# One bank for two running sums, a ring of four banks, the gate's Silu taken from its bank, and six places for the groups' rows

**Profiler page.** One profiled execution on the slowest core, in us unless ns is written; L12 is line 12 of the kernel. 1 busy time (PEld: TensorE's weight loads), 2 busy tenths in 40 slices (PEclk: granted clock), 3 DMA queues, 4 the chain that ended last, 5 costly groups with the idle time before them and its releaser, 6 DMA issues. The chain is left out here.

```text
span 2846.3 us, 39313 instructions
## 1 busy us (share of the span) xinstructions
PE 2362.6 (83%) x12716; PEld 1915.7 (67%) x12716; DVE 1900.5 (67%) x3947; ACT 1605.1 (56%) x3625; POOL 1749.4 (61%) x1988
## 2 busy tenths in 40 slices
PE   7999997798979858798989876989797776666798
PEld 5888886586769755686768755877697642122698
DVE  4333235679577765878378666786678678879466
ACT  4555666576646655666466664666565555443253
POOL 1111123398659874898369854995499748768356
PEclk8999999899979978999999888999999778878899
DMA  4436223222312232232213132231321233313142
GB/s 157 189 127 229 97 80 126 83 94 76 107 59 94 68 119 86 71 114 65 94 61 112 49 129 83 61 122 55 107 93 42 74 112 102 85 45 98 38 144 101
DMA packets 123896, 273.80 MB, mean 96 GB/s; under 512 B 9213, under 2 KB 64125, under 8 KB 114092
## 3 DMA queue, kind: packets, MB, share of 16 engines
q1 hardware_dynamic: 120108, 263.37, 28.5%
q0 software_dynamic: 3584, 7.92, 0.7%
HBM read 215.93 MB, written 58.48 MB: 96 GB/s over the span
## 5 line engine op out<-in xcount | busy, mean ns | idle before, releaser
L1957 POOL TENSOR_TENSOR sb_sc<-sb_bc,sb_du 128x512 f32<-128x512 f32 x512 | 666.1, 1307 | 111.3 <-issue 48.2
L1970 POOL TENSOR_TENSOR sb_ya<-sb_ya,sb_sc 128x512 f32<-128x512 f32 x384 | 497.4, 1296 | 46.7 <-DVE sb_sc L1228 46.7
L657 PE MATMUL ps<-sb_w,sb_fa 128*128 128x256 f32 x2048 | 491.5, 383 | 5.2 <-ACT sb_fa L1572 3.5
L657 PEld LDWEIGHTS ps<-sb_w,sb_fa 128*128 128x128 f32 x2048 | 375.8, 193 | 49.5 <-issue 3.8
L1694 ACT ACTIVATE ps<-sb_dl,sb_aneg 128x512 f32<-128x512 f32 x512 | 350.0, 687 | 99.4 <-DVE sb_sc L1228 90.2
L1216 DVE TENSOR_TENSOR_SCAN ps<-ps,sb_hl,sb_sc 128x512 f32<-128x512 f32 x240 | 307.1, 1283 | 71.4 <-ACT ps L1694 64.7
L1216 DVE TENSOR_TENSOR_SCAN ps<-ps,sb_sc 128x512 f32<-128x512 f32 x240 | 293.0, 1224 | 76.2 <-ACT ps L1694 73.3
L1228 DVE TENSOR_TENSOR sb_sc<-ps,sb_bc 128x512 f32<-128x512 f32 x480 | 321.9, 671 | 0.0
L1572 ACT ACTIVATE sb_fa<-ps,sb_b1n 128x256 f32<-128x256 f32 x512 | 211.1, 464 | 152.4 <-PE ps L441 152.3
L802 PE MATMUL ps<-sb_sc,sb_pack 128*128 128x512 f32 x256 | 161.2, 735 | 96.8 <-DVE sb_sc L1228 86.6
L1842 POOL TENSOR_SCALAR sb_g_rs<-sb_g_ss 128x2 f32<-128x2 f32 x148 | 30.6, 207 | 309.7 <-ACT sb_g3xh L1460 94.5
(11 more groups left out here) (388 smaller groups left out, 6254.3 us busy)
## 6 DMA issues: line engine op xcount, KB each, us to landing
sb_bc<-b_and_c SPq DMA_DIRECT2D x128, 512.0 KB, 5.2
sb_w<-w_parts SPq DMA_DIRECT2D x15, 2048.0 KB, 7.7
sb_wq<-w_qkv_parts SPq DMA_DIRECT2D x15, 1536.0 KB
sb_w<-in_w SPq DMA_DIRECT2D x16, 1024.0 KB
sb_raw<-in_mw SPq DMA_DIRECT2D x16, 1024.0 KB, 8.8
gate_z<-sb_xin SPq DMA_DIRECT2D x30, 256.0 KB, 2.1
sb_zt<-gate_z SPq DMA_DIRECT2D x30, 256.0 KB, 5.5
expert_in<-sb_bb SPq DMA_DIRECT2D x5, 1032.0 KB, 13.3
```

The source lines that it names most:

```text
L657: ins = pe.matmul(acc[:, v * D:(v + 1) * D], fa[i % 3][:, h * 256 + v * 128:h * 256 + (v + 1) * 128], w2[:, 2 * f + h, :], start=(f == 0 a ...
L1957: p.tensor_tensor(db[m % RING], bc[:, i % 3, 0, :], dus[u][:, c, :], ALU.mult).then_inc(S("bm"), 1)
L1970: p.tensor_tensor(yas[u][:, c, :], yas[u][:, c, :], db[m % RING], ALU.add).then_inc(S("ad"), 1)
```

**Old kernel.**

| | us |
|---|---|
| median of three runs | 2859.62 |
| the three runs | 2863.69, 2845.04, 2859.62 |
| the profiled execution, its own time | 2847.63 |
| its span | 2846.3 |

**Reference program.**

```
x = x + ln(encoder(ln(x)))   # 4 layers; linear attention, then a feed-forward of 256 -> 1024 -> 256
x = x + ln(lora_mix(ln(x)))  # 8 gated adapters of rank 16 and a base product
x = x + ln(mamba(ln(x)))     # below
x = x + ln(experts(ln(x)))   # 8 experts, each row to its best one, at most 320 rows each

# linear attention, one head                      # mamba, one sequence of 512 rows, 512 channels, 16 states
qp, kp = elu(q) + 1, elu(k) + 1                   xin, z = split(x @ W_in)
kv   = sum over the rows of kp * v                xc = silu(conv4(xin))
ksum = sum over the rows of kp                    h[t] = h[t-1] * exp(delta * A) + delta * xc * B
out  = (qp . kv) / (qp . ksum)                    y = sum over states of h * C + xc * D ; y * silu(z)
```

**Patch.**

1. `kv_ps` and `acc_ps` are now one bank, and bank 4 joins the ring, which has four. A layer's first `key_sums` waits until the last group of the layer before has been taken out of the accumulator (`xf`), and its first `feed_down` waits until the key-value sums have been taken (`kvm`). `key_sums` of group 0 moves behind the keys of group 1 (`KS_FIRST`). From unit 6 on, one bank and three of the ring are held, which again leaves one.
2. ACT takes the Silu of z straight from its bank, in the unit's input part, where it copied it. The Silus of the output part are gone (30 of `zt`, 2 of `xin`), and DVE's multiplication waits for the load of `zt` itself.
3. The rows of the groups lie in six places taken in turn over batches, `(4b + g) % 6`, for four fixed ones; `hT` and `hL` have two places each for four, and `high_parts` waits for the readers of two turns back.
4. Idle matmuls: 7 ahead of the transposes of the mix for g 0 to 2 of every batch (none before), 6 for g 3 (4), 1 ahead of `tr2` of g 2 in every layer (none), and 20 + 10 behind the last unit (28 + 16).
5. Planned times: `K_ACT` 1.37 to 2.77 puts the copy to `hT` of a later group ahead of the second half's keys on ACT; small moves in `LOAD`, `PRE[0]`, `UNIT[7]`, `DELAY[0]`, `X_ACT[1]` and others. Many constants only get a name.

```diff
-        ring = Banks(banks[0:3])
-        acc_ps, kv_ps = banks[3], banks[4]
+        ring = Banks(banks[0:3] + banks[4:5])
+        acc_ps = kv_ps = banks[3]
...
-                        yield keys_at(b, l, g, 0) + K_SUM + 1.2 * t
+                        yield (lay(b, l, BASE_A[kind(b, l)][g] + KS_FIRST) if g == 0 else keys_at(b, l, g, 0) + K_SUM) + 1.2 * t
...
+                        if g == 0 and t == 0 and k:
+                            pe.wait_ge(S("xf"), k)
...
+                            if g == 0:
+                                pe.wait_ge(S("kvm"), b * L + l + 1)
...
-                        copy(xin[c % 2][:, 0:512], where["wz", m][:]).then_inc(S("zi"), 1)
+                        e.activation(xin[c % 2][:, 0:512], where["wz", m][:], ACT.Silu).then_inc(S("zi"), 1)
...
-                        if u == NU - 1 and c >= 2:
-                            yield P - 8.9
-                            e.wait_ge(S("zi"), q + 1)
-                            e.activation(gate(u, c), gate(u, c), ACT.Silu).then_inc(S("zs"), 1)
-                            continue
-                        yield P + (-10.0, -9.0, 2.5, 3.2)[c]
-                        e.wait_ge(S(f"d_z{c % 2}"), 32 * u + 16 * (c // 2) + 16)
-                        e.activation(zt[c % 2][:], zt[c % 2][:], ACT.Silu).then_inc(S("zs"), 1)
...
-                        v.wait_ge(S("zs"), q + 1)
+                        if u == NU - 1 and c >= 2:
+                            v.wait_ge(S("zi"), q + 1)
+                        else:
+                            v.wait_ge(S(f"d_z{c % 2}"), 32 * u + 16 * (c // 2) + 16)
...
+        at = lambda b, g: (4 * b + g) % NX
+        turn = lambda b, l, g, up: 8 * (b * L + l) + 4 * up + g
...
+                    n = turn(b, l, g, which == "tr3")
+                    if n >= NH:
+
+                        last, up, i = (n - NH) // 8, (n - NH) // 4 % 2, (n - NH) % 4
+                        if up:
+                            e.wait_ge(S("w1"), 16 * last + 4 * i + 4)
+                        else:
+                            e.wait_ge(S("q"), 4 * last + i + 1)
+                            e.wait_ge(S("kv"), 8 * last + 2 * i + 2)
...
-K_ACT = 1.37
+K_ACT = 2.77
...
+KS_FIRST = 21.95
...
-WARM_TR2 = (0, 0, 0, 0)
+WARM_TR2 = (0, 0, 1, 0)
...
-WARM_MIX = (0, 0, 0, 0)
-WARM_MIX3 = (4, 0, 0, 0)
+WARM_MIX = (7, 0, 0, 0)
+WARM_MIX3 = (6, 0, 0, 0)
...
-WARM_END = (18, 18, 20, 6, 28, 16)
+WARM_END = (18, 18, 20, 6, 20, 10)
```

More of the change, by code:

```diff
@@ L63 @@
 AHEAD_AT = (0.0, 24.52, 24.66, 28.43, 30.57, 34.37, 37.28, 40.35, 43.84)
-LOAD = 10.49
+LOAD = 11.19
 TAIL = (-21.92, -11.51, 3.8, 25.73)
@@ L343, in tail, with turned @@
             return ENC[b] + (L * LAYER + TAIL[g] + TAILS * off) * SLOW[b]
+        def turned(b, l, g, up):
+            n = turn(b, l, g, up) % NH
+            return hT[n], hL[n]
         def up_at(b, l, g, f):
@@ L428, in transposes, with idle @@
                 return ins
-            def idle(n, bank=None):
-                o = bank[:, 0:128] if bank is not None else kv_ps[:, 272:400]
+            def idle(n, bank):
                 for _ in range(n):
-                    pe.matmul(o, C["ident"][:], C["ident"][:], start=True, stop=True, skip_group_check=True)
+                    pe.matmul(bank[:, 0:128], C["ident"][:], C["ident"][:], start=True, stop=True, skip_group_check=True)
             by_k = [(0, 0), (1, 0), (0, 1), (1, 1)]
@@ L497, in features @@
                     loaded = which == "tr1" and b and l == 0
-                    ins = transposes(bank, xh[g], by_k, freed,
+                    ins = transposes(bank, xh[at(b, g)], by_k, freed,
                                      ((f"d_x{g}", loads(b, 2)) if loaded else (f"lna_g{g}", j + 1),),
@@ L510, in queries @@
                     where["q", k] = bank
-                    idle(WARM_Q[g])
                     if freed:
@@ L541, in keys_values @@
                         for kk in range(2):
-                            mm3(bank[:], [x[:, kk, t * 128:(t + 1) * 128] for x in (hT[g], hL[g])],
+                            mm3(bank[:], [x[:, kk, t * 128:(t + 1) * 128] for x in turned(b, l, g, 0)],
                                 [wq[:, h, kk, D:3 * D] for h in range(2)], kk == 0, False)
@@ L577, in attend @@
                         for c in range(2):
-                            ins = pe.matmul(bank[:, c * 136:(c + 1) * 136], xh[g][:, t, c * 128:(c + 1) * 128],
+                            ins = pe.matmul(bank[:, c * 136:(c + 1) * 136], xh[at(b, g)][:, t, c * 128:(c + 1) * 128],
                                             kvm[:, c, :], start=True, stop=True)
@@ L588, in attended @@
                     where["tr2", k] = bank
-                    ins = transposes(bank, xh[g], by_t, freed, (("an", 2 * k + 2),), spare=WARM_TR2[g])
+                    ins = transposes(bank, xh[at(b, g)], by_t, freed, (("an", 2 * k + 2),), spare=WARM_TR2[g])
                     ins.then_inc(S("tr2"), 1)
@@ L598, in project @@
                     where["wo", k] = bank
-                    idle(WARM_WO[g])
                     if freed:
@@ L668, in mix @@
                     where["trg", r] = bank
-                    ins = transposes(bank, xh[g], by_t, freed, ((f"lna_g{g}", j + 1),), spare=spare[0])
+                    ins = transposes(bank, xh[at(b, g)], by_t, freed, ((f"lna_g{g}", j + 1),), spare=spare[0])
                     ins.then_inc(S("trg"), 1)
@@ L783, in steps @@
                             pe.wait_ge(S("xf"), 4 * NB * L)
-                            held = [kv_ps, acc_ps]
-                            for n in range(2):
+                            held = [acc_ps]
+                            for n in range(3):
                                 bank, freed = ring.take()
@@ L1043, in queries @@
                     v.wait_ge(S("qx"), k + 1)
[L1044 removed]
+                    v.scalar_tensor_tensor(out=flat(xh[at(b, g)]), in0=eq[k % 2][:], scalar=1.0, in1=where["q", k][:],
                                            op0=ALU.min, op1=ALU.max).then_inc(S("qe"), 1)
@@ L1107, in group_tails @@
                     v.wait_ge(S("gy"), r + 1)
-                    sums(xh[g], key, 2)
+                    sums(xh[at(b, g)], key, 2)
                     yield tail(b, g, 0.0) + 12.0
@@ L1138, in group_tails @@
                     v.wait_ge(S("gxo"), r + 1)
-                    sums(xh[g], key, 2)
+                    sums(xh[at(b, g)], key, 2)
                     yield tail(b, g, 0.0) + MIXED[13]
                     v.wait_ge(S("lna_" + key), norm(b, OUT) + 1)
-                    v.tensor_tensor(xb[g][:], xb[g][:], xh[g][:], ALU.add).then_inc(S("xm"), 1)
+                    v.tensor_tensor(xb[at(b, g)][:], xb[at(b, g)][:], xh[at(b, g)][:], ALU.add).then_inc(S("xm"), 1)
             def unit_input():
                 for u in range(NU):
-                    yield PRE[u] + 3.0
+                    yield PRE[u] + IN_DVE[0]
                     if u == 0:
@@ L1467, in apply_group @@
                 for t in range(2):
-                    ins = e.activation(xh[g][:, t, :], x[:, t, :], ACT.Identity, bias=nm[:, t:t + 1], scale=rs[:, t:t + 1])
+                    ins = e.activation(xh[at(b, g)][:, t, :], x[:, t, :], ACT.Identity, bias=nm[:, t:t + 1], scale=rs[:, t:t + 1])
                 ins.then_inc(S(f"lna_g{g}"), 1)
@@ L1523, in high_parts @@
                     e.wait_ge(S(which), k + 1)
-                    copy(flat(hT[g]), where[which, k][:]).then_inc(S(which + "h"), 1)
+                    n = turn(b, l, g, which == "tr3")
[6 more added lines that the diff above has]
+                            e.wait_ge(S("kv"), 8 * last + 2 * i + 2)
+                    copy(flat(hT[n % NH]), where[which, k][:]).then_inc(S(which + "h"), 1)
             def queries():
@@ L1556, in attended @@
                     e.wait_ge(S("tr2"), k + 1)
-                    copy(flat(xh[g]), where["tr2", k][:]).then_inc(S("ac"), 1)
+                    copy(flat(xh[at(b, g)]), where["tr2", k][:]).then_inc(S("ac"), 1)
             def feed():
```

211 lines of the change are left out of this document (107 added, 104 removed).

**After the run.** Change in run time: -1.5%.

| | before | changed |
|---|---|---|
| median | 2855.24 us | 2812.77 us |
| lowest to highest | 2845.04 to 2863.69 | 2808.64 to 2816.72 |
| span of the profiled execution | 2846.3 | 2814.5 |

The ratio is 0.9853, with a 95% interval of 0.9813 to 0.9892: 1.5% faster, where 0.3% was forecast.

What follows compares the result with a forecast made beforehand. It took PE to bound batch 0's encoder, DVE's chain unit 6's steps, and short waits between engines the unit transitions. Gains 22.7 less costs 14.5 gave 8.2 us faster: 2851 us, range 2820 to 2878.

Steps and rivals of the forecast that it cites:

- A tenth of 80 is 8 us: Fourth bank in the ring: a tenth of PE's bank waits returns at the end, gain 8 us, bounds 0 and 80.
- The 80 us of waits: PE's waits for ring banks: 53.6 us in 20 waits, plus smaller kinds put at half as much again.
- hardly a wait is left to win: Batch 0's encoder, 50 to 450: PE busy 389.3 of 400 us, so each added matmul costs its length.
- Rival (a): The ring pays: the fourth bank recovers 45% of the 80 us, 28 more, giving 2823 us; chance 0.27.
- Its clock that rises between the units: Between units: PE's chains close up and the granted clock of 0.80 rises with them; chance 0.27.
- Sharing the bank: Two added waits at layer borders are met before PE asks: cost 0, up to 15 x 1 us at worst.
- Places and planned times: Six row places, two of hT, K_ACT and LOAD: added waits already met, copy inside the margin; cost 0.
- 7 + 3 + 2.7 - 4.5 - 5: Z's Silu: gains 7 (unit ends), 3 (group 3's tail), 2.7 (unit 7's end); costs 4.5 (unit 6), 5 (units 0, 4).
- where I had 14: Unit ends: 2 us less waiting by DVE's multiplication at each of seven, 14 us, half counted as gain 7.
- 5 us of cost: Steps of units 0 and 4: about four table loads each, 5.1 us each, half taken; between 0 and 10.3.
- the price of 1.28 us a switch: ACT's table loads: 1.28 us each, without the drain that would make a switch about 2.66 us.
- three groups pay ... 7.2 us on a full PE: Idle matmuls ahead of the mix and tr2: 7.2 us of PE time, taken as cost 5, between 0 and 7.2.

Runs made afterwards that it cites:

- a_ring3: Changed kernel with its ring cut back to three banks, the shared bank kept and bank 4 unused until unit 6: 2847.96 us, 0.9978 of the kernel before.
- b_zearly: Kernel before with only z's Silu taken from its bank in the input part, ring of three: 2846.38 us, ratio 0.9982.
- a_zlate: Changed kernel with z copied in the input part and its Silu back in the output part: 2819.03 us, 0.9875 of the kernel before.
- parts 1 and 2: Kernel before with the shared bank, ring of four, moved key sums and z's Silu from its bank: 2813.03 us, ratio 0.9874.
- part 1 alone: Kernel before with only the shared bank, ring of four and moved key sums: 2833.39 us, 0.9929; run again, 2835.4 us, 0.9934.
- mix: Kernel before, ring of three, with only the new idle matmuls ahead of the mix's transposes (7 and 6): 2847.58 us, ratio 0.9984.
- a_places: Changed kernel with four fixed places for the groups' rows and four for hT and hL: 2811.16 us, 0.9863 of the kernel before.
- a_times: Changed kernel with all planned times as before, only group 0's key sums at their new place: 2813.19 us, 0.985 of the kernel before.
- a_warm: Changed kernel with the old counts of idle matmuls: 2814.91 us, 0.9861 of the kernel before.

**Why the prediction was wrong, step by step.**

**The fourth bank: the step that failed.** "A tenth of 80 is 8 us." Alone the fourth bank is worth 17 us in the median, 29 between two profiled executions of like clock; taken out of the changed kernel it costs 35. The 80 us of waits were about right: the gaps over 1 us that the fourth bank shortened come to 89. The return was mis-sized: 28.9 is over a third of 80, and 35 is 0.44 of it. It was taken from one instance, one of the longest waits. For the four longest a tenth was not too low: 2.1 us came out of their 38.1, and none at the earlier trace rows itself. The other 27 us came with waits of 1 to 6 us and with shorter ones, and the sum gave those the return of the longest. Part of the short ones the view of waits can't name. So "hardly a wait is left to win", said of the windows' 389 of 400 us, was false: by 440 the ring of four has won 6.0 us there, and 12.9 in the changed kernel against a_ring3. Rival (a), with 36 us and a chance of 0.27, had the size right. Its clock that rises between the units did not come: 0.80 before, 0.79 after in the windows above.

**Sharing the bank: right.** Cost 0, measured 0.9996.

**Places and planned times: right.** Cost 0; 0.9863 and 0.985 without them, 0.9853 with.

**Z's Silu: right in sum, and mostly in its parts.** The sum had 7 + 3 + 2.7 - 4.5 - 5, net 3; measured 5 alone, uncertain by 4, and 6 in the changed kernel, uncertain by more than that. What DVE's multiplication waited for in the changed kernel, to set against the earlier trace rows:

```profile
  DMA sb_zt<-gate_z: 20.4, 8
  POOL sb_ya L1987: 5.1, 3
```

35.3 us became 20.4 of waiting for the load: 15 gone, where I had 14. At the end of unit 7's steps the gap of the earlier trace rows is absent, and the steps are 3.3 us shorter, where I had 2.7; b_zearly has 3.1. (In a_zlate the gap is back, 2.71 us, and yet these steps take 136.8 us as in the changed kernel, so there something else made up for it.) In unit 6 DVE waits four times for exponentials around the z:

```profile
2365.32 1.23 DVE L1232 TENSOR_TENSOR_SCAN ps<-ps,sb_sc 128x512 f32<-128x512 f32 x1 [2.05 <-ACT ps L1722]
2369.30 1.22 DVE L1232 TENSOR_TENSOR_SCAN sb_sc<-ps,sb_sc 128x512 f32<-128x512 f32 x1 [2.16 <-ACT ps L1722]
2375.10 1.23 DVE L1232 TENSOR_TENSOR_SCAN ps<-ps,sb_sc 128x512 f32<-128x512 f32 x1 [4.00 <-ACT ps L1722]
2379.08 1.23 DVE L1232 TENSOR_TENSOR_SCAN ps<-ps,sb_sc 128x512 f32<-128x512 f32 x1 [2.74 <-ACT ps L1722]
```

These are 11.0 us. Over all of the unit's steps it is 12.2 us, where the kernel before had 5.7. The steps are 3.8 us longer, where I had 4.5. The pairs that differ in part 2 alone give more: 163.0 to 169.7 in b_zearly, 162.9 with part 1 and 170.2 with parts 1 and 2. So the cost was rather 7, within the bounds given. Units 0 and 4, for which I took 5 us of cost, grew shorter by 8.6 and 1.8; of those 8.6, 4.7 come with part 1 alone. The sum counted the loads around z and not those that leave: between a unit's first and last exponential unit 0 has six loads before and after, unit 4 four and six, unit 6 eight and fourteen. The load takes 1.28 us with the exponential right behind it, so the price of 1.28 us a switch held, and the 2.66 us of the Trainium skill's "ScalarE: Activation LUTs" did not show here:

```profile
2360.68 0.69 ACT L1722 ACTIVATE ps<-sb_dl,sb_aneg 128x512 f32<-128x512 f32 x1
2361.39 1.28 ACT L1671 ACT_TABLE_LOAD   x1
2362.69 0.60 ACT L1671 ACTIVATE sb_xin<-ps 128x512 f32<-128x512 f32 x1
2363.30 1.28 ACT L1722 ACT_TABLE_LOAD   x1
2364.60 0.69 ACT L1722 ACTIVATE ps<-sb_dl,sb_aneg 128x512 f32<-128x512 f32 x1
```

**Idle matmuls: the cost isn't there, and with part 1 alone the sign is wrong.** The step "three groups pay ... 7.2 us on a full PE" priced their length alone, as if nothing else followed from them. Cost 5 was forecast; measured 0 in the changed kernel, a gain of some 4 on the kernel before, and of 14 to 21 with part 1 alone. At the end, PE starts the experts' transposes 11.3 us after the idle matmuls begin, against 12.7, so 1.4 of the 2 forecast:

```profile
2659.97 9.43 PE L454 MATMUL ps<-sb_pack 128*128 128x128 f32 x60 [2.48 <-DVE sb_gidx L1356]
...
2671.22 1.09 PE L448 MATMUL ps<-sb_pack,sb_eh 128*128 128x128 f32 x8 [1.82 <-DMA sb_eh<-expert_in]
```

**Adding up.** My sum treated the parts as independent. Ratios alone: part 1 0.9929, part 2 0.9982, mix 0.9984; their product is 0.9895. The change as a whole is 0.9853. Some 12 us lie between, with intervals that together allow 15, so this is a likely gain and not a shown one. Part 1 with part 2, or with the mix, already has most of it.

**Still open.** Whether parts 1 and 2 gain more together than apart, and by which instructions. Of the 12.7 us between the traces of part 1 and of parts 1 and 2, 6.2 lie in the stretch ahead of unit 4, at a clock of 0.73 and 0.82; without the fourth bank part 2 leaves that stretch as it was (66.2 and 66.4 us). The 6.6 us that the changed kernel gives back ahead of unit 4 go with the clock too. The windows of the kernel before and of the changed one:

```profile
1688.00:1754.00 66.00, 43.85 (x164) 28.76 (x164) 38.39 (x92) 37.41 (x65) 23.27 (x31) 0.84 0.28 85
```

```profile
1663.00:1736.00 73.00, 50.02 (x170) 32.51 (x170) 39.85 (x92) 40.46 (x69) 23.43 (x32) 0.72 0.26 77
```

They are given back in a_places as well (72.9 us), and not in a_times, a_warm or a_zlate (66.2, 68.2, 67.2), each by one trace. What decides between the two kinds, and whether the lower clock is the cause of the longer stretch or comes with it, is not shown; that idle matmuls or part 2 work through it is likely, and only argued.

**What to carry to other kernels.**

A ring of buffers that is one short taxes many users a little: here the four longest waits gave back 2.1 of 38.1 us, and 27 came from waits of a few us and less. So don't read the return of a buffer from its longest wait and lay it on all; take several waits of each size. Some of the short ones a grouped row counts as busy time. Compare the time of a group of like instructions where the ring is tight with the same group where it is not (1.56 against 1.09 us here) before pricing the buffer. And when two versions keep the same order, lay their traces over each other instruction by instruction; it tells at once where time is won and where it is given back. Sort the differences by the granted clock at each, and lay two executions of one program over each other too: what differs there is not the change.
